# Moving W1's preparation out of the query loop of a fused two-layer kernel

**Profiler page.** The page is one execution under the profiler, slowest core; times in us unless marked ns, Lnnn a source line. Parts: engine busy times, 40 slices in busy tenths (PEclk is TensorE's granted clock), DMA queues, the critical chain, the costliest instruction groups (busy, mean ns, idle before and its releaser), DMA issues.

```text
span 294.2 us, 5189 instructions
## 1 busy us (share of the span) xinstructions
PE 257.6 (88%) x1876; PEld 204.3 (69%) x1876; DVE 226.3 (77%) x459; ACT 143.9 (49%) x232; POOL 99.3 (34%) x145
## 2 busy tenths in 40 slices
PE   6999977899998888685559999998799999999993
PEld 5876465578997676574536777676588888888882
DVE  7788639868788899786267888786876887887884
ACT  2665042343002477242333435279468768768750
POOL 2998230100320177473554877431002011011000
PEclk9999999999999999796869999999599999999998
DMA  7982000002900000000090000005480000000002
GB/s 171 244 235 17 1 0 0 3 0 42 285 6 3 3 0 0 2 0 3 11 277 2 2 4 0 3 1 139 149 287 2 0 2 0 0 2 2 0 0 71
DMA packets 25000, 14.50 MB, mean 49 GB/s; under 512 B 11792, under 2 KB 21685, under 8 KB 24976
## 3 DMA queue, kind: packets, MB, share of 16 engines
q1 hardware_dynamic: 24432, 13.89, 17.6%
q0 software_dynamic: 544, 0.29, 0.7%
HBM read 13.55 MB, written 0.62 MB: 48 GB/s over the span
## 4 chain that ended last, share of the span: by engine, by line
PE 57%; DVE 28%; POOL 8%; issue 4%; ACT 2%; POOLq 0%; DVEq 0%; ACTq 0%
PE ps L839 13%; PE ps L841 13%; PE ps L840 13%; PE ps L992 3%; PE ps L936 3%; DVE n L1524 3%; DVE arena L1533 3%; PE ps L900 2%; PE ps L1083 2%; POOL w_lo L499 1%; PE ps L1138 1%; POOL arena L578 1%; DVE arena L1611 1%; PE ps L1054 1%; DVE arena L1377 1%
## 5 line engine op out<-in xcount | busy, mean ns | idle before, releaser
L839 PE MATMUL ps<-act_hi,w_hi 128*128 128x512 f32 x120 | 48.7, 406 | 3.2 <-DVE arena L1377 2.2
L783 ACT ACTIVATE att_bias<-ps,bias 128x512 f32<-128x512 f32 x64 | 43.2, 689 | 15.7 <-PE ps L841 15.6
L841 PE MATMUL ps<-act_hi,w_lo 128*128 128x512 f32 x120 | 47.1, 392 | 0.0
L840 PE MATMUL ps<-act_lo,w_hi 128*128 128x512 f32 x120 | 46.9, 391 | 0.0
L1702 DVE TENSOR_TENSOR g_lo<-att_bias,g_hi 128x1024 fp32r<-128x1024 f32 x32 | 38.9, 1225 | 1.2 <-ACT g_hi L790 0.6
L839 PEld LDWEIGHTS ps<-act_hi,w_hi 128*128 128x128 f32 x120 | 22.7, 189 | 10.2 <-issue 5.5
L841 PEld LDWEIGHTS ps<-act_hi,w_lo 128*128 128x128 f32 x120 | 22.5, 188 | 5.2
L840 PEld LDWEIGHTS ps<-act_lo,w_hi 128*128 128x128 f32 x120 | 22.6, 189 | 4.3
L1698 DVE CAST g_hi<-att_bias 128x1024 fp32r<-128x1024 f32 x16 | 11.1, 692 | 12.4 <-ACT att_bias L783 12.4
L627 ACT ACTIVATE act_hi<-act_T 128x512 fp32r<-128x512 f32 x6 | 3.8, 629 | 33.1 <-DVE act_T L1238 19.2
L675 ACT ACTIVATE xc<-ps 128x512 f32<-128x512 f32 x18 | 10.6, 596 | 17.5 <-PE ps L841 17.5
(11 more groups left out here) (288 smaller groups left out, 603.4 us busy)
## 6 DMA issues: line engine op xcount, KB each, us to landing
arena<-gate_m SPq DMA_DIRECT2D x16, 256.0 KB, 5.2
w_stage<-in_L_ffn_W SPq DMA_DIRECT2D x1, 2048.0 KB, 10.1
w_stage<-in_L_ffn_W SPq DMA_DIRECT2D x8, 256.0 KB, 4.4
x_tok<-in_x SPq DMA_DIRECT2D x2, 256.0 KB, 3.2
w_stage<-in_L_ffn_w_gate SPq DMA_DIRECT2D x1, 512.0 KB, 4.8
w_stage<-in_L_ffn_w_up SPq DMA_DIRECT2D x1, 512.0 KB, 6.5
w_stage<-in_L_cond_Wq SPq DMA_DIRECT2D x1, 512.0 KB, 6.5
f_down<-in_L_ffn_w_down SPq DMA_DIRECT2D x1, 512.0 KB, 6.0
```

Of the source, the lines that this page charges most:

```text
L783: act.activation(gelu[:, k % 2, b, :], bank(b), ACT.Gelu, bias=bias1[:, c:c + 1])\
L839: pe.matmul(dst, wh, xh, start=first, stop=False)
L840: pe.matmul(dst, wh, xl, start=False, stop=False)
L841: return pe.matmul(dst, wl, xh, start=False, stop=last)
```

**Old kernel.**

| | us |
|---|---|
| median of 3 runs (295.78 to 297.43) | 297.31 |
| the profiled execution | 296.27 |
| span of its trace (first to last instruction) | 294.2 |
| busy: PE, DVE, ACT, POOL | 257.6, 226.3, 143.9, 99.3 |
| mean granted TensorE clock | 0.956 |
| chain of waits: PE, DVE, POOL, ACT | 57%, 28%, 8%, 2% of the span |

**Reference program.**

```
x = x + F(C(x))          # C: 8 experts of width 64, top 2, leaky gate, plus a shared expert
                         # F: 16 experts, grouped top 4, silu gate, plus a shared expert
x = x + M(A(x))          # A: layer norm, 16 query heads of 64, one key/value head, one null key,
                         #    normed q and k, relative-position bias, causal mask, softmax, W_out, layer norm
                         # M: 8 experts, hidden 512, top 2:
xhat = (x - mean) / sqrt(var + eps)
a = gelu((xhat * ln_g[e] + ln_b[e]) @ W1[e] + b1[e])
y[e] = a @ W2[e] + b2[e] + x ;  out = sum_e gate[e] * y[e]
```

**Change tried.** Nothing of the arithmetic changes but where its steps run.

- **Load.** W1 is loaded by two DMAs: experts 0 to 6 as soon as F's weights are split (their columns), expert 7 once the query weights are split. Both are now ahead of the relative-position bias in SyncE's queue. W2 is loaded expert by expert, each once that expert's W1 work is done, with a semaphore for each.
- **TensorE.** `shift_bias` of experts 0 to 3 follows F's units 3 to 6, that of experts 4 to 7 follows the scores of tile 2 in the head of the attention. `turn_keys` is a turn earlier and alternates between PSUM banks 6 and 7. `scores(0)` comes before the last `q_turn`.
- **ScalarE.** `high_w1` of experts 0 and 1 lies within F's units 12 and 14, 2 to 6 directly behind F's last unit, 7 behind the query loop. ScalarE now copies the turned keys, in turns 4 to 6. The table of the exponential is loaded before the last `q_turned`.
- **GpSimd.** The low part of experts 0 and 1 comes before the bias's masking, 2 to 4 behind it, 5 and 6 between the two halves of the layer norm, 7 behind the two first subtractions of the attention. The masked biases of tiles 5 to 7 come directly behind the layer norm. The scaled W1 goes to a scratch tile, so GpSimd no longer waits for TensorE's `shift_bias`.
- **VectorE.** It no longer copies turned keys; the keys' norms come a tile sooner; the bias is added in two halves.

```diff
@@ -389,6 +391,15 @@
                     .then_inc(ld["att"], 16)
+            w1_stage = w_stage[:, 0:M_EXP * M_FF].rearrange("p (e f) -> p e f", f=M_FF)
+            w1_rows = a["L1_ffn_W1"].rearrange("e h f -> h e f")
+            sp.wait_ge(pool_lo, CH_Q)
+            sp.wait_ge(act_chunk, CH_Q)
+            sp.dma_start(w1_stage[:, 0:M_EXP - 1], w1_rows[:, 0:M_EXP - 1]).then_inc(ld["w1"], 16)
+            sp.wait_ge(pool_lo, CH_N)
+            sp.wait_ge(act_chunk, CH_N)
+            sp.dma_start(w1_stage[:, M_EXP - 1], w1_rows[:, M_EXP - 1]).then_inc(ld["w1_last"], 16)
@@ -398,20 +409,16 @@
                 sp.dma_start(base_bias[s * LEN:(s + 1) * LEN, :, :], bias_dram.rearrange("h i j -> i h j")).then_inc(ld["bias_r"], 16)
-            sp.wait_ge(pool_lo, CH_N)
-            sp.wait_ge(act_chunk, CH_N)
-            w1_stage = w_stage[:, 0:M_EXP * M_FF].rearrange("p (e f) -> p e f", f=M_FF)
-            sp.dma_start(w1_stage, a["L1_ffn_W1"].rearrange("e h f -> h e f")).then_inc(ld["w1"], 16)
...
             sp.dma_start(k_tok[:, TILES, :], a["cond_64"][0, :].partition_broadcast(P)).then_inc(ld["null"], 16)
-            sp.wait_ge(pool_w1, M_EXP)
-            sp.wait_ge(act_w1, M_EXP)
...
             for e in range(M_EXP):
+                sp.wait_ge(pool_w1, e + 1)
+                sp.wait_ge(act_w1, e + 1)
+                sp.wait_ge(pe_b1, e + 1)
                 sp.dma_start(w2_stage[:, e], a["L1_ffn_W2"][e].rearrange("(b p) c -> p b c", p=P))\
-                    .then_inc(ld["w2"], 16)
+                    .then_inc(w2_in[e], 16)
@@ -522,6 +529,19 @@
             position_rstd(1, 4)
+            def low_w1(e):
+                pool.wait_ge(act_w1, e + 1)
+                if e >= 1:
+                    pool.wait_ge(pool_w1, e)
+                c = slice(e * M_FF, (e + 1) * M_FF)
+                link(pool.tensor_tensor(r_big[:, :], w_stage[:, c],
+                                        vec[:, V_LNG + e:V_LNG + e + 1].broadcast_to([P, M_FF]), ALU.mult))
+                pool.tensor_tensor(w_lo[:, c], r_big[:, :], w_hi[:, c].bitcast(f32), ALU.subtract)\
+                    .then_inc(pool_w1, 1)
+            pool.wait_ge(v_comb, 2)
+            low_w1(0)
+            low_w1(1)
@@ -530,6 +550,8 @@
                 pool.wait_ge(pool_bias, s + 1)
+            for e in range(2, 5):
+                low_w1(e)
@@ -540,11 +562,18 @@
                 rstd_of(s, slice(s * HT, (s + 1) * HT))
+                pool.wait_ge(v_xn, s + 1)
+                if s == 0:
+                    low_w1(5)
+                    low_w1(6)
...
                     .then_inc(pool_bias, 1)
+            for t in range(5, TILES):
+                masked_bias(t)
@@ -553,16 +582,6 @@
                 .then_inc(pool_k, 1)
-            for e in range(M_EXP):
-                pool.wait_ge(act_w1, e + 1)
...
@@ -600,6 +619,7 @@
             subtract(1)
+            low_w1(M_EXP - 1)
@@ -669,6 +689,19 @@
             act.activation(rp_h[:, 1, :], rp_h[:, 0, :], ACT.Silu).then_inc(act_rp, 1)
+            def high_w1(e):
+                act.wait_ge(ld["w1" if e < M_EXP - 1 else "w1_last"], 16)
+                act.wait_ge(v_small, 4)
+                if e < 2:
+                    act.wait_ge(pe_up, 2 * C_BLK)
+                elif e < M_EXP - 1:
+                    act.wait_ge(pe_up, 2 * C_BLK + 2 * F_BLK)
+                else:
+                    act.wait_ge(pe_q, TILES)
+                c = slice(e * M_FF, (e + 1) * M_FF)
+                act.activation(w_hi[:, c], w_stage[:, c], ACT.Identity, scale=vec[:, V_LNG + e:V_LNG + e + 1])\
+                    .then_inc(act_w1, 1)
@@ -677,11 +710,15 @@
                         gate_rows_high(1, s, F_EXP)
+                if u in (2 * C_BLK + 12, 2 * C_BLK + 14):
+                    high_w1((u - 2 * C_BLK - 12) // 2)
...
                     act.activation(rp_h[:, 1, :], rp_h[:, 0, :], ACT.Silu).then_inc(act_rp, 1)
+            for e in range(2, M_EXP - 1):
+                high_w1(e)
@@ -701,12 +738,18 @@
                                ACT.Copy).then_inc(act_qT, 1)
-            def high_w1(e):
-                act.wait_ge(ld["w1"], 16)
...
+            def turned_keys(c):
+                act.wait_ge(pe_kT, c + 1)
+                for h in range(2):
+                    rows = slice(h * DH, (h + 1) * DH)
+                    if c < HALVES:
+                        ins = act.activation(k_diag[rows, c * HT * BPT:(c + 1) * HT * BPT, h, 0:LEN],
+                                             bank(6 + c)[rows, :].rearrange("p (b k) -> p b k", k=LEN), ACT.Copy)
+                    else:
+                        ins = act.activation(k_diag[rows, :, h, LEN], bank(6)[rows, 0:SEQ], ACT.Copy)
+                ins.then_inc(act_kd, 1)
+            act.wait_ge(ready, 9)
@@ -722,8 +765,11 @@
                     q_turned(t - 1)
-                high_w1(t)
+                if 4 <= t < 7:
+                    turned_keys(t - 4)
+            act.activation(std[:, 1:2], eps[:, 0:1], ACT.Exp)
             q_turned(TILES - 1)
+            high_w1(M_EXP - 1)
@@ -734,7 +780,7 @@
             def high_w2(e):
-                act.wait_ge(ld["w2"], 16 * M_EXP)
+                act.wait_ge(w2_in[e], 16)
@@ -949,12 +995,24 @@
             second_logits(0)
+            def shift_bias(e):
+                pe.wait_ge(ld["w1" if e < M_EXP - 1 else "w1_last"], 16)
+                pe.wait_ge(v_small, 4)
+                pe.wait_ge(v_T, 3)
+                for i in range(e * M_BLK, (e + 1) * M_BLK):
+                    mm = pe.matmul(bank(6)[:, i:i + PAD], w_stage[:, i * P:(i + 1) * P],
+                                   vec[:, V_LNB + e:V_LNB + e + PAD], start=True, stop=True)
+                mm.then_inc(pe_b1, 1)
...
                     second_logits(1).then_inc(pe_log, 1)
+                if 3 <= j < 7:
+                    shift_bias(j - 3)
@@ -993,6 +1051,7 @@
             pe.wait_ge(ld["fd"], 32)
+            pe.wait_ge(v_b1, 1)
@@ -1013,15 +1072,6 @@
             mm.then_inc(pe_down, 1)
-            def shift_bias(e):
-                pe.wait_ge(ld["w1"], 16)
...
@@ -1064,10 +1114,10 @@
                 pe.wait_ge(v_k, 1)
-                if c >= 1:
-                    pe.wait_ge(v_kd, c)
+                if c >= HALVES:
+                    pe.wait_ge(act_kd, c - 1)
                 for t in range(c * HT, min((c + 1) * HT, TILES + 1)):
-                    mm = pe.transpose(bank(6)[:, (t % HT) * P:(t % HT + 1) * P],
+                    mm = pe.transpose(bank(6 + c % 2)[:, (t % HT) * P:(t % HT + 1) * P],
@@ -1077,7 +1127,7 @@
                     pe.wait_ge(v_qhat, TILES - 1 + t)
-                pe.wait_ge(v_kd, 3)
+                pe.wait_ge(act_kd, 3)
@@ -1091,14 +1141,12 @@
                     q_rows(t + 2)
+                if t == TILES - 1:
+                    scores(0)
                 q_turn(t)
-                if t == TILES - 1:
-                    scores(1)
-                shift_bias(t)
-                if 4 <= t < 7:
-                    turn_keys(t - 4)
-                if t == TILES - 2:
-                    scores(0)
+                if 3 <= t < 6:
+                    turn_keys(t - 3)
+            scores(1)
@@ -1180,6 +1229,9 @@
                     scores(t + 2)
+                if t == 0:
+                    for e in range(M_EXP // 2, M_EXP):
+                        shift_bias(e)
@@ -1430,7 +1482,15 @@
             f_unit(7)
+            def first_bias(n):
+                c = slice(n * M_EXP * M_BLK // 2, (n + 1) * M_EXP * M_BLK // 2)
+                dve.wait_ge(pe_b1, (n + 1) * M_EXP // 2)
+                dve.tensor_tensor(bias1[:, c], bank(6)[:, c], vec[:, V_B1 + c.start:V_B1 + c.stop], ALU.add)\
+                    .then_inc(v_b1, 1)
             rp_norm(1)
+            first_bias(0)
@@ -1548,17 +1608,6 @@
                     .then_inc(v_k, 1)
-            def turned_keys(c):
-                dve.wait_ge(pe_kT, c + 1)
...
@@ -1570,13 +1619,11 @@
                     keys_and_values(1)
+                q_norm(t)
+                if t == 2:
+                    key_norms()
                 if t == 3:
-                    key_norms()
-                if t == 4:
                     normed_keys()
-                q_norm(t)
-                if t >= 5:
-                    turned_keys(t - 5)
@@ -1666,10 +1713,9 @@
             scored(1)
-            dve.wait_ge(pe_b1, M_EXP)
-            dve.tensor_tensor(bias1[:, :], bank(7)[:, 0:M_EXP * M_BLK], vec[:, V_B1:V_B2], ALU.add)
...
             turned_probs(0)
+            first_bias(1)```

GpSimd from the layer norm to the attention, in the kernel before (`arena` at L551 and L553 are the keys, at L569 the scores; `rstd` is the layer norm's):

```order
L537 TENSOR_TENSOR var_e<-mv,eps_t 128x4 [waits v_var,pool_bias]
L538 TENSOR_TENSOR rstd<-var_e,half_neg 128x4 [waits pool_chain]
L537 TENSOR_TENSOR var_e<-mv,eps_t 128x4 [waits v_var]
L538 TENSOR_TENSOR rstd<-var_e,half_neg 128x4 [waits pool_chain]
```

(12 more changed lines are left out.)

21 lines of the change are left out of this document (2 added, 19 removed).

**Effect.** New time over old: 0.9645, so faster.

| | before | changed | ratio, 95% interval |
|---|---|---|---|
| median of the executions | 296.99 us (4) | 287.16 us (4; 284.46 to 290.81) | 0.9645 [0.9559, 0.9732] |
| profiled execution | 296.27 us | 286.14 us | |
| its span, mean granted clock of TensorE | 294.2 us, 0.956 | 284.3 us, 0.984 | |

The changed kernel is 9.8 us faster by these medians and 10.5 by the ratio; 287.0 was forecast, in a range of 283.5 to 291.5. The three that are kept spread by 3.7 us and follow the granted clock: spans of 282.7, 284.3 and 286.4 us at 0.994, 0.984 and 0.973. The granted clock turns out to be half of this case.

What follows compares the result with a forecast made beforehand. VectorE was taken to bound the query loop, a chain of hand-overs the attention's head. Terms summed to -9.9 us from the profiled 296.27, giving 286.4; the median forecast was 287.0, range 283.5 to 291.5.

Steps and rivals of the forecast that it cites:

- D: Units ahead of the layer norm: four `shift_bias` on TensorE, partly in gaps, cost +1.1 us (bounds 0.8 and 3.5).
- E: Layer norm, first half: VectorE's four small operations may wait for GpSimd's low parts, +1.5 us (bounds 0 and 2.4).
- F: Layer norm, second half: low parts of experts 5 and 6 and VectorE's operations exclude each other, +1.8 us (0.9 to 2.8).
- G: Behind the norm: tile 0's clamp waits for one of GpSimd's masked biases, +0.8 us (0 to 1.3).
- A: Query loop: faster clamps and key operations, no copies or key wait on VectorE, -8.1 us.
- B: Attention's head: from VectorE's last scaling to the product with the values, 14.7 us becomes 8.8, -5.9 us.
- C: First tile of the attention: TensorE idles 2.1 us instead of 6.1 and keeps its full clock, -1.1 us.
- 1 (the norm costs more): Layer norm: GpSimd's low parts run late and VectorE loses each contest; about 290.3 us; chance 0.17.
- 2: Layer norm costs little: small operations meet no GpSimd operation; 3 us less, about 284; chance 0.14.
- 3: TensorE stays at its lower clock from the query loop's first gap until the values; +12.2 us, 299; chance 0.03.
- 4: Head: late `act_kd`, or `low_w1(7)` waiting for ScalarE, at worst halves B, 290; chance 0.10, shared with a short clock fall.
- signs of being wrong: Prediction wrong if VectorE's tile takes over 3.5 us, the clock falls in the loop, or the layer norm grows over 6.

Runs made afterwards that it cites:

- e3: Changed kernel with VectorE's four small operations ahead of the norm's statistics moved into gaps of F's units 8 and 9; 284.00 us, 0.9603 of the kernel before.
- e2: Changed kernel with GpSimd's low parts of W1 of experts 5, 6 and 7 moved into the last stage; 287.91 us, 0.9699 of the kernel before.
- e4: Changed kernel with TensorE's bias products of experts 0 to 3 moved into its idle stretch before turning the first normed tiles; 287.84 us, 0.9663 of the kernel before.
- e5: e2 plus 14 products nobody reads in TensorE's idle stretch before it turns the first normed tiles; 281.99 us, 0.9585 of the kernel before.
- e9: Kernel before plus products nobody reads in TensorE's four long idle stretches (query loop, first scores, first values, last stage); 288.94 us, 0.9752 of the kernel before.
- e1: Changed kernel with keys' norm, turning and copying a tile later again and VectorE copying; W1 work stays moved; 293.64 us, 0.9909 of the kernel before.
- e10: Changed kernel plus products nobody reads before turning the first normed tiles, before the first values and in the last stage; 284.37 us, 0.9585 of the kernel before.

**Why the prediction was right, and where not.**

The sum came out almost exactly, -9.9 in the span for -9.9 summed, and term by term most of it did. In the two largest terms that is in part luck, as said below.

| term | forecast | measured | where |
|---|---|---|---|
| D, F's units | +1.1 | +1.1 | first product of F's down tiles 72.78 to 73.85 |
| E, first half | +1.5 | +2.4 | first sum +3.5, less D: the upper bound |
| F, second half | +1.8 | +1.6 | 9.30 to 10.93 between the sums |
| G, masked biases | +0.8 | +0.7 | clamp of tile 0, 0.91 for 0.17 |
| A, query loop | -8.1 | -8.2 | sum of tile 2 to last scaling |
| B, head | -5.9 | -5.6 | last scaling to values |
| C, first tile | -1.1 | -1.3 | values to tile 7's transpose |
| last stage | 0 | -0.6 | M's length 90.3 to 89.7 |

**D and G** were right in size and cause. **E** was right in cause, and e3 shows it: out of GpSimd's way the first sum comes 3.45 us sooner, 1.1 of it the four small operations' own time and 2.4 what they had lost. Three of the four met a GpSimd operation, and lost 0.5, 0.8 and 1.1 us: the whole of E. The multiplication of 0.20 us takes 1.29 and ends at 87.33, just behind GpSimd's operation, which had begun 0.03 us before it and ends at 87.28. The Trainium skill, "SBUF — State Buffer", section "Who interferes with whom", says that whoever issues first holds the shared ports for the whole instruction. The trace agrees.

**F** had the right number by half of its causes. The prediction named the exclusion of VectorE and GpSimd; it did not see that delaying the first root by 3.5 us, while F's products have run out, leaves TensorE idle for 3.71 us and costs its clock, and that this alone gives the same time. e2, e4 and e5 show both.

**A and B, the step that failed**: "the wait 2.5" of A and the 14.7 us of B were booked as the order's, and the clock was given 1.1 us, in C alone. The stretches at a low clock had been read the earlier trace rows, and their price was not carried into the terms that contain them. e9 against before gives it, by milestones of one execution each: 1.6 in the query loop (28.8 to 27.2 from the sum of tile 2 to the last scaling), 1.9 in the head (15.9 to 13.9), 1.5 from the values to the last stage, 2.6 in the last stage (90.3 to 87.6): 7.5 us of span that the kernel before lost to the clock, 0.15 in F set against it. The changed kernel still loses 1.8 of these in its last stage. What the order won by itself is 6.6 in A (5.0 by W1's work leaving, e9 to e1, and 1.6 by the keys, e1 to the changed kernel) and 3.7 in the head (13.9 to 10.2), less the 5.8 of D to G: 4.5, near the 4.6 that e10 is below e9. The other 5 of the 9.9 are clock. Within A the split was off too: the keys' part was summed to 4.8 and is 1.6. How the head's 3.7 divide stays open, since e1's clock had fallen in it. A and B have the right size by luck: their prices were read from stretches at the lower clock, and the changed order happened to give the clock back together with the work.

**Rivals.** 1 (the norm costs more) came true for E only, and 2 not at all. 3 named the clock and had the sign wrong: loop, head and first tiles did not fall where they had fallen before, and 5.0 of the 9.9 us came from that. 4: the roots behind ScalarE's copies were late by 0.04 and 0.53, 0.7 forecast; `act_kd` never was, and `low_w1(7)` started at once behind the subtraction. Of the signs of being wrong one showed: behind that late root a tile of VectorE took 3.66 us, over 3.5; the plain tiles took 3.13 and 3.17.

**Open.** Why the clock falls in one execution and not in the next with the same work in front is not settled; filler in the gap removes the falls it was tried against, though e10 shows others where it does not stand. So idle time matters; how much is allowed is not shown.

**What to carry to other kernels.**

Before an order of work is changed, read the granted clock of each stretch and ask what the stage would take at the full one; a few products that nobody reads, put into TensorE's idle stretches, answer most of it in one run, and won 8.3 us here without moving anything. A delay counted on one engine starves another: where two waits ended within 0.1 us of each other, taking one away gave nothing. Work moved into GpSimd's holes cost nothing here beside VectorE's operations that read PSUM (the sum kept its 0.69 us, a tile's scaling its 1.22), and much beside its small ones in SBUF; those are cheap to move instead (e3).
